# A macaron block with a Mamba mixer: dt of both halves as a pair, a different order of blocks, and reordered work in the second FFN

### What does this kernel compute?

```python
def bitlinear(x, w):                      # weights to -1, 0, 1 times their mean magnitude
    return layer_norm(x) @ ternarize_weights(w).T
def ffn(x, w_fc, w_proj):                 # 256 -> 1024 -> 256
    return bitlinear(gelu(bitlinear(x, w_fc)), w_proj)
def mixer(u):
    zxbcdt = u @ in_proj_w.T
    z, xBC, dt_raw = split(zxbcdt, [512, 512 + 768])     # dt_raw has 64 heads
    xBC = silu(causal_conv(xBC, 4 taps) + conv_b)
    x, B, C = split(xBC, [512, 512 + 128])
    dt = softplus(dt_raw + dt_bias); A = -exp(A_log)
    y = chunked_scan(x, dt, A, B, C) + x * D
    yg = y * silu(z)
    return (yg * rsqrt(mean(yg * yg) + EPS) * norm_weight) @ out_proj_w.T
x = x + 0.5 * ffn(layernorm(x)); x = x + mixer(layernorm(x)); x = x + 0.5 * ffn(layernorm(x))
```

### Which lines change?

Six edits. The dt products of both halves are issued together, interleaved, after turn 3, into bank ps_c, which was free then, instead of ps_a[0]. Five xBC blocks of the first half come ahead of turn 3 and the sixth behind it; all six blocks of the second half follow. On VectorE neg_a moves ahead of the norm of the second half, end_diag moves to GpSimd, and the two operations on the range (low, beyond) move behind the first mask. The output product of tile 2 is issued in two parts with turn 4 between them. In the second FFN's list on VectorE, the residual and statistics of tile 3 move ahead of one low half (hidden), and the last low half moves ahead of added(2).

```diff
-        ps_tot, ps_colsum = ps_c, ps_y[:, 0:DM]
+        ps_tot, ps_colsum, ps_dt = ps_c, ps_y[:, 0:DM], ps_c[:, 0:HALF]
...
# GpSimd, ahead of the additions of its block's second half
+                    pool.wait_ge(l_tail, 16)
+                    pool.wait_ge(s_exps, 3)
+                    nc.gpsimd.tensor_tensor(end_diag[:, :, :], end_exp[:, :].unsqueeze(2).to_broadcast([P, CPH, HEADS]),
+                                            head_ident_sb[:, :].unsqueeze(1).to_broadcast([P, CPH, HEADS]), ALU.mult).then_inc(s_diag, 1)
                     pool.wait_ge(s_sdt, 1)
...
# ScalarE
-            nc.scalar.activation(dt_abs[:, :], ps_a[0][:, 0:HALF], ACT.Abs, bias=dt_bias_sb[:, 0:1]).then_inc(s_dta, 1)
-            nc.scalar.activation(dt_pos[:, :], ps_a[0][:, 0:HALF], ACT.Relu, bias=dt_bias_sb[:, 0:1]).then_inc(s_dta, 1)
+            nc.scalar.activation(dt_abs[:, :], ps_dt, ACT.Abs, bias=dt_bias_sb[:, 0:1]).then_inc(s_dta, 1)
+            nc.scalar.activation(dt_pos[:, :], ps_dt, ACT.Relu, bias=dt_bias_sb[:, 0:1]).then_inc(s_dta, 1)
...
# VectorE
             stats(3)
+            dve.wait_ge(s_expa, 1)
+            nc.vector.tensor_scalar(neg_a[:, :], a_log_sb, -1.0, None, ALU.mult).then_inc(s_prep, 1)
             normed(3)
...
-            dve.wait_ge(s_expa, 1)
-            nc.vector.tensor_scalar(neg_a[:, :], a_log_sb, -1.0, None, ALU.mult).then_inc(s_prep, 1)
...
             nc.vector.tensor_tensor(shrink_dt[:, :], shrink[:, :], dt[:, :], ALU.mult).then_inc(s_sdt, 1)
-            nc.vector.tensor_tensor(end_diag[:, :, :], end_exp[:, :].unsqueeze(2).to_broadcast([P, CPH, HEADS]),
-                                    head_ident_sb[:, :].unsqueeze(1).to_broadcast([P, CPH, HEADS]), ALU.mult).then_inc(s_diag, 1)
-            nc.vector.tensor_reduce(low[:, :], mid[:, :], axis=AX.X, op=ALU.min).then_inc(s_low, 1)
-            dve.wait_ge(s_low, 1)
-            nc.vector.tensor_scalar(beyond[:, :], low[:, :], -LIMIT, None, ALU.is_lt).then_inc(s_low, 1)
...
             mask(0)
+            nc.vector.tensor_reduce(low[:, :], mid[:, :], axis=AX.X, op=ALU.min).then_inc(s_low, 1)
+            dve.wait_ge(s_low, 1)
+            nc.vector.tensor_scalar(beyond[:, :], low[:, :], -LIMIT, None, ALU.is_lt).then_inc(s_low, 1)
             taps(4, 1)
...
             hidden(2, 0)
-            hidden(2, 1)
             residual(3)
             stats(5)
+            hidden(2, 1)
             normed(5)
...
             hidden(3, 2)
+            hidden(3, 3)
             added(2)
-            hidden(3, 3)
...
# TensorE
-            def product_dt(h):
-                pe.wait_ge(s_xhi, 3 + h)
+            def product_dt():
+                pe.wait_ge(s_xhi, 4)
                 for e, (k, w, x) in enumerate(PARTS):
-                    last = nc.tensor.matmul(ps_a[0][h * HEADS:(h + 1) * HEADS, 0:HALF], w[:, k, DT_COL:DT_COL + HEADS],
-                                            x[:, k, half_of(h)], start=(e == 0), stop=(e == len(PARTS) - 1))
-                if h == 1:
-                    last.then_inc(s_dt, 1)
+                    for h in range(2):
+                        last = nc.tensor.matmul(ps_dt[h * HEADS:(h + 1) * HEADS, :], w[:, k, DT_COL:DT_COL + HEADS],
+                                                x[:, k, half_of(h)], start=(e == 0), stop=(e == len(PARTS) - 1))
+                last.then_inc(s_dt, 1)
...
-                if h == 0 and i == CB - 1:
-                    pe.wait_ge(s_dta, 2)
...
-            product_dt(0)
-            for i in (0, 1, 3, 4):
+            pe.wait_ge(s_xhi, 3)
+            for i in range(CB - 1):
                 product_xbc(i, 0)
             turn_rows(3)
-            product_xbc(2, 0)
-            product_dt(1)
-            for i in range(CB - 1):
+            product_xbc(CB - 1, 0)
+            product_dt()
+            for i in range(CB):
                 product_xbc(i, 1)
-            for h in range(2):
-                product_xbc(CB - 1, h)
...
-            def output(n):
+            def output(n, blocks=range(XB)):
...
-                for j in range(XB):
+                for j in blocks:
                     last = nc.tensor.matmul(ps_o, ygT[:, j, :], w_out_sb[:, j, :], start=(j == 0), stop=(j == XB - 1))
-                last.then_inc(s_po, 1)
+                if XB - 1 in blocks:
+                    last.then_inc(s_po, 1)
...
-            output(2)
+            output(2, range(0, XB // 2))
             turn_rows(4)
+            output(2, range(XB // 2, XB))
             carried(6)
```

### Where does the old version spend its time?

The page is one execution under the profiler, slowest core; times in us unless marked ns, Lnnn a source line. Parts: engine busy times, 40 slices in busy tenths (PEclk is TensorE's granted clock), DMA queues, the critical chain, the costliest instruction groups (busy, mean ns, idle before and its releaser), DMA issues. The chain is left out here.

```text
span 112.1 us, 2121 instructions; the slowest of 8 cores (111.2 to 112.1 us)
## 1 busy us (share of the span) xinstructions
PE 96.7 (86%) x769; PEld 61.7 (55%) x769; DVE 83.1 (74%) x213; ACT 64.4 (57%) x124; POOL 31.2 (28%) x46
## 2 busy tenths in 40 slices
PE   5996899799987959999989999998998989999500
PEld 2351577478754847864453362566458856886300
DVE  0578889677979696999968679979658368179760
ACT  4407899975952766879976734233324982685000
POOL 2140000002032270028498948531800220002020
PEclk9999999999999999999999999999999999999995
DMA  3989998000000000000000000000000000000202
GB/s 85 275 237 302 306 311 294 27 0 3 9 0 0 0 6 0 0 0 0 0 0 0 0 0 0 0 0 3 9 0 0 0 6 0 0 0 6 102 7 95
DMA packets 1166, 5.84 MB, mean 52 GB/s; under 512 B 128, under 2 KB 128, under 8 KB 640
## 3 DMA queue, kind: packets, MB, share of 16 engines
q1 hardware_dynamic: 1152, 5.66, 17.0%
HBM read 5.13 MB, written 0.52 MB: 50 GB/s over the span
## 5 line engine op out<-in xcount | busy, mean ns | idle before, releaser
L642 DVE SCALAR_TENSOR_TENSOR gates<-g,fc_s,gates 128x512 f16<-128x512 f32 x16 | 11.7, 747 | 5.9 <-ACT gates L393 5.9
L1021 PE MATMUL ps_a<-xhi,w_fc_tern 128*128 128x256 f16 x56 | 12.8, 273 | 1.0 <-DVE xlo L636 0.6
L383 ACT ACTIVATE g<-ps_a,fc_s 128x512 f32<-128x512 f32 x14 | 9.4, 677 | 6.5 <-PE ps_a L1023 6.5
L1023 PE MATMUL ps_a<-xlo,w_fc_tern 128*128 128x256 f16 x56 | 12.8, 272 | 0.0
L281 POOL TENSOR_TENSOR g_rstd<-g_eps,neg_half 128x2 f32<-128x2 f32 x4 | 2.8, 690 | 35.3 <-DVE g_eps L667 35.3
L393 ACT ACTIVATE gates<-g,fc_s 128x512 f16<-128x512 f32 x16 | 11.4, 720 | 0.4
L1067 PE MATMUL ps_q<-ones_f 128*128 128x512 f16 x27 | 9.3, 504 | 1.8 <-POOL w_proj_tern L270 1.3
L276 POOL TENSOR_TENSOR xrstd<-xvar,neg_half 128x2 f32<-128x2 f32 x6 | 4.7, 783 | 15.0 <-DVE xvar L617 15.0
L1055 PE MATMUL ps_p<-w_proj_tern,gates 128*128 128x257 f16 x64 | 8.5, 275 | 0.0
L1055 PE MATMUL ps_q<-w_proj_tern,gates 128*128 128x257 f16 x64 | 8.5, 275 | 0.0
L1257 PE MATMUL ps_c<-tail_sb,ygT 128*128 128x256 f32 x32 | 7.9, 391 | 0.0
(11 more groups left out here) (192 smaller groups left out, 225.7 us busy)
## 6 DMA issues: line engine op xcount, KB each, us to landing
w_in_raw<-in_w_in SPq DMA_DIRECT2D x1, 1344.0 KB, 15.3
tail_sb<-in_tail SPq DMA_DIRECT2D x1, 1042.0 KB, 18.0
w_fc_raw<-in_w_fc SPq DMA_DIRECT2D x1, 1024.0 KB, 8.3
w_proj_raw<-in_w_proj SPq DMA_DIRECT2D x1, 1024.0 KB, 11.5
out<-x SPq DMA_DIRECT2D x2, 256.0 KB, 2.7
front_sb<-in_front SPq DMA_DIRECT2D x1, 320.0 KB, 3.2
front_sb<-in_front SPq DMA_DIRECT2D x1, 256.0 KB, 3.3
```

The costliest lines, as they stand in the source:

```text
L383: nc.scalar.activation(g[:, i % 3, :], hidden_bank(r, j), ACT.Gelu, scale=fc_scale).then_inc(s_gelu, 1)
L642: nc.vector.scalar_tensor_tensor(pair_view(glo, r, j), halves(g[:, i % 3, :]), g_scale, pair_view(ghi, r, j), ALU.mult, ALU.subtract).then ...
L1021: nc.tensor.matmul(bank[:, b * HALF:(b + 1) * HALF], w_fc_tern[:, k, cols], xhi[STAGE[u]][:, k, tok], start=(k == 0), stop=False)
L1023: last = nc.tensor.matmul(bank[:, b * HALF:(b + 1) * HALF], w_fc_tern[:, k, cols], xlo[STAGE[u]][:, k, tok], start=False, stop=(k == KX - 1))
```

### How long did it take before?

| | |
|---|---|
| median of 3 runs | 114.43 us (114.28 to 114.7) |
| the profiled execution | 113.91 us |
| its span, slowest of 8 cores | 112.1 us (111.2 to 112.1) |
| busy: TensorE, VectorE, ScalarE, GpSimd | 96.7, 83.1, 64.4, 31.2 us |
| mean granted TensorE clock, by core | 0.977 to 0.994 |

### What happened to the run time?

The kernel now needs 2.8% less time.

The kernel after takes 111.2 us (111.18 and 111.27 us), the kernel before 114.39 us (median of 4), and the ratio is 0.9719 (95% interval 0.9686 to 0.9752). The forecast was 111.6 us. In some executions some cores were granted a TensorE clock of 0.81 for a part of the program, which lengthens the whole time (two more runs of the kernel after took 120.4 and 120.9 us, and all eight of the last two experiments 120.5 to 121.1 us), so the experiments are compared by a stretch of the trace on cores at full clock, and by the whole time only beside it.

The account below looks back on a forecast made before the run. TensorE is busy for 86% of the span, but waits for others set its pace where the change acts. 1.7 + 0.35 + 0.6 + 0.4 = 3.05 us gives 111.4; with 0.2 us allowed, 111.6 us, range 110.8 to 112.8.

Parts of the forecast that it names:

- ScalarE's copy of the second turn: Front: with five blocks ahead of the transposes, the copy to xm comes about 1.0 us sooner and idle time shrinks.
- The dt products of both halves issued as a pair: Front, TensorE: the two halves' products go to different array columns and overlap, so one dt product of 1.08 us goes.
- The carry through the scan: Scan: of TensorE's 1.9 us lead at the first z product, 1.7 us is carried through.
- VectorE's small operations coming back later: Front, VectorE: it loses end_diag (0.42 us) and two small range operations, which come back later.
- The output product in two parts: Tile 2: transposes come 1.0 us forward, but carried products still come first, so the FFN gains only 0.35 us.
- The residual ahead of a low half: Second FFN, VectorE: the last residual ahead of the second half gives 0.6 us at the second half's transposes.
- The last low half ahead of the additions: End, VectorE: it gains 0.75 us, but the displaced additions then hold VectorE, leaving 0.4 us.
- The forecast's strongest way to a slower kernel: end_diag on GpSimd delays pool block additions and gates, the scan waits: 115.2 us; chance of slower 0.03.

Follow-up runs that it names:

- the last two experiments: Kernel after with tile 3's residual and statistics moved back: stretch 70.52 us; kernel after with neg_a, end_diag and range operations moved back: 70.80 to 70.90 us.

### Why was the prediction right, and which of its terms were not?

The kernel became 3.2 us faster (114.39 to 111.2 us, ratio 0.9719, interval 0.9686 to 0.9752) where 111.6 was forecast. The numbers below are of one stretch of the trace, on cores at full clock, from ScalarE's copy of the first transposed half, where the mixer starts, to VectorE's last additions: 73.55 us before, 70.42 after, 3.13 less.

**Main cause: the mixer's front, 2.05 of the 3.13 us.** With the new front alone (everything up to the scan; the rest as before) the stretch was 71.50 us. Most of it is one wait that the new order of blocks removes.
- ScalarE's copy of the second turn (the transposes that bring the sequence's second half) no longer waits behind a tap of the convolution. In the kernel before, that tap waited for a block product that TensorE issued behind the turn, so ScalarE idled 0.81 us and TensorE 1.14 us for it. Nothing but putting the copy ahead of that tap in the kernel before brought the stretch to 72.35 us: 1.20 us. The forecast had this step: it expected the copy about 1.0 us sooner, and the copy came 1.32 us sooner.
- The dt products of both halves issued as a pair, together with a channel block moved up ahead of the turn: the other 0.86 us at the first z product (15.11 us before, 13.91 with the copy alone, 13.05 after). It is one block product fewer behind the turn. The two dt products run at the same time, 8 instructions in the 1.08 us that 4 took; the forecast had this step too. Pulling them apart cost 1.19 us. But the pair pays only because a fifth block fills the slot ahead of the turn: with the pair and the blocks in the old order the front gave nothing (first z product at 15.13 us, before 15.11), and TensorE idled 0.76 us ahead of the turn instead. The Trainium skill, page "TensorE: Matmul & The Clock Gate", section "Part 3: Packing small matmuls — row/col tiling", says that small matmuls can run concurrently in the same array, each at a column position that follows from where its output starts in PSUM; the trace agrees, with 1.08 us for both products, whose outputs start at partitions 0 and 64.

**The carry through the scan was rated too low.** The forecast let 1.7 us of an expected lead of 1.9 reach the end. TensorE gained 2.06 us and all of it arrived: 2.06 at the first transposes of the scan, 2.05 at the end. What was taken for a loss, VectorE's small operations coming back later, was a condition of the gain: with all of them back in their old places (neg_a, end_diag and the two range operations) the lead at the first z product was the same, but the stretch was 0.45 us longer. ScalarE then took a silu late, and its next gate held the first product within a tile, which started 0.35 us later. So the 2.05 us is the work of the copy, the pair with its block, and the VectorE edits together; the last of them gave nothing while the old order of blocks stood.

**The output product in two parts**, with the transposes for the second FFN between them, was put at 0.35 us and gave 0.48 us at that FFN's first product (48.36 to 47.88 us in the stretch). The step was right: the transposes move by 0.86 us, and the scan's carried products still stand in between.

**The residual ahead of a low half: the term that failed.** VectorE took the last residual and its statistics ahead of one low half (the remainder that f16 rounding leaves) of the second FFN. This was put at 0.6 us and is worth 0.10: with it undone the stretch was 70.52 us. The residual did come 0.5 us sooner. But the low half that it displaced now runs on VectorE beside GpSimd's power for the same norm, and the power takes 1.13 us instead of 0.70, so xn, the normed rows, came only 0.06 us sooner. The forecast priced the power as if its neighbour didn't matter, though in the kernel before the same power already took 1.12 us beside such a low half, in the first FFN at 31.32 us. The Trainium skill, page "SBUF — State Buffer", section "Who interferes with whom", states that a VectorE instruction with two inputs in SBUF contends with a GpSimd instruction that reads SBUF; the low half has g and the high half as such inputs, and the trace agrees, with 0.70 us alone, 1.13 beside the low half, and 0.69 beside a VectorE operation that has one of its two inputs in PSUM.

**The last low half ahead of the additions** was put at 0.4 us and gave about 0.5. With the new front alone the stretch was 71.50 us; with this and the split of the output product added it was 70.52, and 0.48 of that was there at the second FFN's first product, which leaves 0.50. No run undid this edit or the split by itself: the two are told apart by where in the stretch the time is gained.

The sum holds, 2.05 + 0.48 + 0.10 + 0.50 = 3.13 us against 3.05 forecast, and that is partly luck: a front 0.35 us and two edits of the back together 0.23 us above their terms made up for a residual 0.50 us below its own. The forecast's strongest way to a slower kernel, end_diag on GpSimd delaying GpSimd's additions and so the scan, didn't happen: end_diag ended at 48.67 us, the additions started at 49.03 behind a wait for VectorE, and its reader on TensorE started at 51.35.

### What carries over to other kernels?

An in-order engine passes a wait on to everything behind it: before taking work off a busy engine, look whether a copy that others need stands behind an operation that waits for something later; here the order of two ScalarE instructions was worth 1.20 us. Work taken off an engine ahead of a wait turns into idle time unless other work moves into the slot; here it was 0.76 us of idle time. And when an operation is moved into the gap left by a GpSimd step, price that step with the neighbour it now gets, and look in the trace for a place where the two already meet.

### What did the runs show of the hardware?

- A power of 128x2 elements on GpSimd took 0.70 us with VectorE idle and 1.13 us when a VectorE operation of 128x512 elements with two SBUF inputs had started 0.17 us ahead of it; it then ended 0.55 us after that operation. Beside VectorE operations of 128x256 elements with one input in SBUF and one in PSUM it took 0.69 us.
- Beside end_diag on GpSimd (128x256 elements, 0.61 us) VectorE's product of two SBUF inputs of 128x256 took 0.54 us, where it took 0.41 with GpSimd idle.
- A step on TensorE between f32 products on 64 columns and products on 128 cost 0.10 us each way, beside the product itself; what causes it is not shown.
- The stretch of 70 us, with the engines tied by semaphores, repeated within 0.04 us from core to core while the clock was full, in seven of the eight kernels, and within 0.1 in the other.
